# Second attention: value products for three steps at a time, row maxima carried by DMA, PSUM areas split 3 and 3

## The diff under test

Value products are issued for three steps together (HOLD), at a lag of three steps in place of two; there are 24 exponential buffers (12 before) and 6 sum buffers (2 before), the latter moved to memory that the first attention has left. All sums but every other one of the last chunk are GpSimd's. The maxima reach the query matrix by two DMAs a chunk instead of three small TensorE products and a ScalarE copy, with queries taken in steps of three for the units. From unit 20 on the units use three PSUM banks (0, 1, 3) and the scores three (4, 5, 6). The number of units in each step, and the place of the copy of the sums, are moved too.

```diff
@@ -64,16 +64,17 @@
 GROUP = 3
 STEPS = JT // GROUP
 NK = NCH * B * STEPS
-SUM_DVE = 5
-EX = 12
-O_LAG = 2
+EX = 24
+ES = 6
+HOLD = 3
+O_LAG = 3
 UNITS = 15
 
 
-UNITS_AT, UNITS_AHEAD = [2, 2, 3, 3, 2, 3], 5
-PARTS_AT, ROW_AT = 4, 5
-
-COPY_AT, TOQ_AT, BACK_AT = 1, 3, 4
+UNITS_AT, UNITS_AHEAD = [3, 3, 1, 3, 4, 1], 5
+PARTS_AT = 4
+
+COPY_AT, TOQ_AT, BACK_AT = 9, 3, 4
 MAXU = [(0, 512), (512, 512), (1024, 512), (1536, 512), (2048, 256)]
 
 
@@ -132,6 +133,7 @@
         negi = put("negi", [SR, SR], F32R, reserve(4 * SR))
         gt = [put(f"gt{b}", [KT, BL, P], F32, reserve(4 * BL * P)) for b in range(B)]
         mst, wh = [], []
+        o_mst = at["p"]
         for b in range(B):
             mst.append(put(f"mst{b}", [P, HL + 2, TW, HH, WL], F32R, reserve(4 * (HL + 2) * ROW)))
             wh.append(put(f"wh{b}", [P, 3, L], F32R, reserve(12 * L)))
@@ -200,9 +202,9 @@
         assert o <= o_u + 4 * 7 * N
         o = o_p
         ex = put("ex", [P, EX, CH], F32, o); o += 4 * EX * CH
-        es = put("es", [P, 2, CH], F32, o); o += 8 * CH
-        fin = put("fin", [P, CH], F32, o); o += 4 * CH
-        onorm = put("onorm", [P, IT, C], F32, o); o += 4 * IT * C
+        es = put("es", [P, ES, CH], F32, o_mst)
+        fin = put("fin", [P, CH], F32, o_mst + 4 * ES * CH)
+        onorm = put("onorm", [P, IT, C], F32, o_mst + 4 * (ES + 1) * CH)
         res = put("res", [B * C, 2, CH], F32, o); o += 8 * CH
         assert o <= o_r
 
@@ -234,8 +236,7 @@
         rz = small[:, 100:118]
         mx = small[:, 120:150].rearrange("p (k t u) -> p k t u", k=2, t=IT)
         mrow = small[:, 152:158].rearrange("p (k t) -> p k t", k=2)
-        mhl = small[:, 160:172].rearrange("p (k t j) -> p k t j", k=2, t=IT)
-        mhr = small[:, 176:182].rearrange("p (k t) -> p k t", k=2)
+        mhl = small[:, 160:172].rearrange("p (k j t) -> p k j t", k=2, t=IT)
         rz2 = small[:, 186:189]
         bd6 = small[0:B * C, 184:185]
 
...
@@ -328,9 +329,20 @@
                         sp.dma_start(prob[WL:P, gi % 2, 0, 1:HS + 1], src[0:P - WL]).then_inc(S[f"halo_lo{gi % 2}"], 16)
                 if gi == 1:
                     more_match_rows(1)
+            def maxima_to_rows(n):
+
+                b, c = divmod(n, NCH)
+                sp.wait_ge(S["m_parts"], n + 1)
+                for j in range(2):
+                    sp.dma_start(qst[b][96 + j:97 + j, CH * c:CH * c + CH].bitcast(F32), mhl[:, n % 2, j]).then_inc(S["m_row"], 16)
+
+            maxima_to_rows(0)
+            maxima_to_rows(1)
             for b in range(B):
                 for c in range(NCH):
                     n = NCH * b + c
+                    if n + 2 < NCH * B:
+                        maxima_to_rows(n + 2)
                     sp.wait_ge(S["o_done"], n + 1)
                     sp.dma_start(out_d[b].rearrange("c h w -> c (h w)")[:, CH * c:CH * c + CH],
                                  res[C * b:C * b + C, n % 2]).then_inc(S[f"out_done{n % 2}"], 16)
@@ -439,10 +451,10 @@
                 if sum_on_dve(step):
                     continue
                 k = GROUP * step
-                if step >= 2:
-                    pool.wait_ge(S["o_mm"], step - 1)
+                if step >= ES:
+                    pool.wait_ge(S["o_mm"], (step - ES) // HOLD + 1)
                 pool.wait_ge(S["s_exp"], k + 2)
-                v = es[:, step % 2]
+                v = es[:, step % ES]
                 own(nc.gpsimd.tensor_tensor(v, ex[:, k % EX], ex[:, (k + 1) % EX], ALU.add))
                 own.wait()
                 pool.wait_ge(S["s_exp"], k + 3)
@@ -677,20 +689,12 @@
                 b, c = divmod(n, NCH)
                 t, u = divmod(i, 5)
                 k = 15 * n + i
-                if k >= 2:
-                    pe.wait_ge(S["a_max"], k - 1)
-                q0 = CH * c + P * t
-                mm(ps[:, k % 2, 0:MAXU[u][1]], qst[b][0:96, q0:q0 + P], kst[b][0:96, MAXU[u][0]:MAXU[u][0] + MAXU[u][1]],
+                if k == UNITS + UNITS_AHEAD:
+                    pe.wait_ge(S["proj_done"], 2 * NCH * B)
+                if last_unit_in_bank(k) >= 0:
+                    pe.wait_ge(S["a_max"], last_unit_in_bank(k) + 1)
+                mm(ps[:, unit_bank(k), 0:MAXU[u][1]], qst[b][0:96, CH * c + t:CH * (c + 1) + t - 2:IT], kst[b][0:96, MAXU[u][0]:MAXU[u][0] + MAXU[u][1]],
                    start=True, stop=True).then_inc(S["a_mm"], 1)
-
-            def max_row(n):
-
-                pe.wait_ge(S["m_parts"], n + 1)
-                if n:
-                    pe.wait_ge(S["m_row"], n)
-                for t in range(IT):
-                    last = mm(ps[96:98, 2, P * t:P * t + P], mhl[:, n % 2, t], wt("ident"), start=True, stop=True)
-                last.then_inc(S["m_mm"], 1)
 
             def sums_to_queries(n):
 
@@ -715,55 +719,54 @@
                 b, c = divmod(n, NCH)
                 k = JT * n + j
                 if j == 0:
-                    pe.wait_ge(S["m_row"], n + 1)
+                    pe.wait_ge(S["m_row"], 32 * (n + 1))
                 if k == 0:
                     pe.wait_ge(S["proj_done"], 2 * NCH * B)
-                if k >= 4:
-                    pe.wait_ge(S["s_exp"], k - 3)
-                mm(ps[:, 3 + k % 4, 0:CH], kst[b][:, P * j:P * j + P], qst[b][:, CH * c:CH * c + CH],
+                if k >= 3:
+                    pe.wait_ge(S["s_exp"], k - 2)
+                mm(ps[:, 4 + k % 3, 0:CH], kst[b][:, P * j:P * j + P], qst[b][:, CH * c:CH * c + CH],
                    start=True, stop=True).then_inc(S["s_mm"], 1)
 
             def weighted_sums(k):
 
                 n, s = divmod(k, STEPS)
-                pe.wait_ge(S["s_exp"], GROUP * (k + 1))
-                on_dve = sum(sum_on_dve(i) for i in range(k + 1))
-                if sum_on_dve(k):
+                pe.wait_ge(S["s_exp"], GROUP * (k + HOLD))
+                on_dve = sum(sum_on_dve(i) for i in range(k + HOLD))
+                if on_dve:
                     pe.wait_ge(S["ex_sum_dve"], on_dve)
-                else:
-                    pe.wait_ge(S["ex_sum"], k + 1 - on_dve)
+                pe.wait_ge(S["ex_sum"], k + HOLD - on_dve)
                 if k == 0:
                     pe.wait_ge(S["v_copied"], 3)
                 if s == 0 and n:
                     pe.wait_ge(S["o_copied"], n)
-                for f in range(GROUP):
-                    mm(ps[32 * f:32 * f + 32, 7, 0:CH], vst[n // NCH][:, GROUP * s + f], ex[:, (GROUP * k + f) % EX],
-                       start=(s == 0), stop=(s == STEPS - 1))
-                mm(ps[96:128, 7, 0:CH], wt("ones")[:, 0:C], es[:, k % 2], start=(s == 0),
-                   stop=(s == STEPS - 1)).then_inc(S["o_mm"], 1)
+                for h in range(HOLD):
+                    for f in range(GROUP):
+                        mm(ps[32 * f:32 * f + 32, 7, 0:CH], vst[n // NCH][:, GROUP * (s + h) + f],
+                           ex[:, (GROUP * (k + h) + f) % EX], start=(s + h == 0), stop=(s + h == STEPS - 1))
+                    last = mm(ps[96:128, 7, 0:CH], wt("ones")[:, 0:C], es[:, (k + h) % ES], start=(s + h == 0),
+                              stop=(s + h == STEPS - 1))
+                last.then_inc(S["o_mm"], 1)
 
             for n in range(-1, NCH * B + 1):
                 for s in range(STEPS):
                     units = [divmod(u, UNITS) for u in unit_range(n, s)]
-                    if s == ROW_AT and n + 1 < NCH * B:
-                        max_row(n + 1)
-                    if units:
-                        max_scores(*units[0])
+                    first = units[:-3] if n < 0 or len(units) > 3 else []
+                    for unit in first:
+                        max_scores(*unit)
                     if n < 0:
                         for m in second_projections(s):
                             project(m)
                     if 0 <= n < NCH * B:
                         for f in range(GROUP):
                             scores(n, GROUP * s + f)
-                    for unit in units[1:2]:
+                    for unit in units[len(first):]:
                         max_scores(*unit)
                     if n < 0:
                         for m in second_projections(s - 1) if s else []:
                             subtract_high(m)
-                    if 0 <= STEPS * n + s - O_LAG < NK:
-                        weighted_sums(STEPS * n + s - O_LAG)
-                    for unit in units[2:]:
-                        max_scores(*unit)
+                    k = STEPS * n + s - O_LAG
+                    if k % HOLD == HOLD - 1 and 0 < k < NK:
+                        weighted_sums(k - HOLD + 1)
                     if n < 0 and s == 0:
                         values(16)
                         values(17)
@@ -790,7 +793,7 @@
 
             def sums_copy(n):
 
-                act.wait_ge(S["o_mm"], STEPS * (n + 1))
+                act.wait_ge(S["o_mm"], STEPS // HOLD * (n + 1))
                 if n:
                     act.wait_ge(S["ot_mm"], n)
```

(46 more changed lines are left out.)

## The program it belongs to

```python
def _L1_conv_ref(x, Wq, bq, Wk, bk, Wv, bv):
    b, c, h, w = x.shape                     # 2, 32, 48, 48
    n = h * w                                # 2304
    q = _conv1x1(x, Wq, bq).reshape(b, c, n)
    k = _conv1x1(x, Wk, bk).reshape(b, c, n)
    v = _conv1x1(x, Wv, bv).reshape(b, c, n)
    scores = jnp.einsum('bci,bcj->bij', q, k)
    attn = jax.nn.softmax(scores, axis=-1)
    out = jnp.einsum('bcj,bij->bci', v, attn)
    return out.reshape(b, c, h, w)
...
x = x + _L0_conv_ref(_gn(x), ...)   # first attention, over patches; the change does not touch it
x = x + _L1_conv_ref(_gn(x), ...)   # second attention
```

## Baseline

| | |
|---|---|
| median of three runs | 424.75 us (419.8 to 425.32) |
| profiled execution | 425.41 us, span 423.6 us |
| TensorE matmul busy | 376.9 us, 89% |
| VectorE busy | 320.8 us, 76% |
| ScalarE busy | 265.1 us, 63% |
| GpSimd busy | 232.3 us, 55% |
| from 290 to 390 us, in stretches of 20 us | TensorE 18.64 to 19.32, VectorE 16.81 to 17.31, ScalarE 10.40 to 12.42, GpSimd 12.68 to 15.15 us busy |

### Its profile

The page is one execution under the profiler, slowest core; times in us unless marked ns, Lnnn a source line. Parts: engine busy times, 40 slices in busy tenths (PEclk is TensorE's granted clock), DMA queues, the critical chain, the costliest instruction groups (busy, mean ns, idle before and its releaser), DMA issues.

```text
span 423.6 us, 7269 instructions
## 1 busy us (share of the span) xinstructions
PE 376.9 (89%) x2480; PEld 269.1 (64%) x2480; DVE 320.8 (76%) x581; ACT 265.1 (63%) x606; POOL 232.3 (55%) x223
## 2 busy tenths in 40 slices
PE   3799996898999998776899899999999999999995
PEld 3687985798978898753566544554554555455442
DVE  4659349988889888786766656888988888898832
ACT  2565567798977898853465835556555555655572
POOL 3162557666765556543200165686677668667851
PEclk9699999999999999999986959999999999999998
DMA  4003410551010101000000000000000000000000
GB/s 139 0 2 39 75 49 1 96 67 49 2 50 2 50 0 51 2 0 0 2 0 0 2 0 2 7 2 5 6 5 2 7 5 2 5 6 5 2 5 11
DMA packets 3444, 7.95 MB, mean 19 GB/s; under 512 B 784, under 2 KB 1424, under 8 KB 3248
## 3 DMA queue, kind: packets, MB, share of 16 engines
q1 hardware_dynamic: 3264, 7.35, 8.2%
q10 hardware_dynamic: 144, 0.14, 0.1%
HBM read 1.47 MB, written 0.59 MB: 5 GB/s over the span
## 4 chain that ended last, share of the span: by engine, by line
PE 56%; DVE 20%; ACT 8%; POOL 7%; issue 6%; DMA 1%; SPq 0%; ACTq 0%; DVEq 0%; POOLq 0%
PE ps L740 11%; PE ps L683 11%; PE ps L723 7%; PE ps L620 4%; PE ps L582 4%; POOL rsum L427 3%; PE ps L607 3%; POOL prob L402 3%; DVE es L1249 3%; ACT yt L899 3%; DVE small L1228 3%; PE ps L594 2%; DVE yb L1137 2%; DVE small L1160 2%; PE ps L710 2%
## 5 line engine op out<-in xcount | busy, mean ns | idle before, releaser
L1228 DVE TENSOR_REDUCE small<-ps 128x1 f32<-128x512 f32 (+1 forms) x180 | 109.7, 633 | 36.2 <-PE ps L683 35.7
L984 ACT ACTIVATE ex<-ps 128x384 f32<-128x384 f32 x216 | 91.4, 494 | 61.3 <-PE ps L723 61.1
L446 POOL TENSOR_TENSOR es<-ex 128x384 f32<-128x384 f32 x58 | 60.3, 1040 | 83.1 <-PE ps L742 49.1
L683 PE MATMUL ps<-kst,qst 96*128 96x512 f32 (+1 forms) x180 | 76.6, 450 | 1.6 <-DVE small L1228 1.3
L427 POOL TENSOR_TENSOR rsum<-rsum,prob 128x576 f32<-128x576 f32 x36 | 50.3, 1397 | 35.6 <-DVE rsum L1182 35.6
L740 PE MATMUL ps<-ex,vst 128*32 128x384 f32 x432 | 62.9, 512 | 7.7 <-DVE es L1249 7.4
L683 PEld LDWEIGHTS ps<-kst,qst 96*128 96x128 f32 x180 | 34.3, 201 | 44.8 <-DVE small L1228 30.4
L449 POOL TENSOR_TENSOR es<-es,ex 128x384 f32<-128x384 f32 x58 | 60.2, 1039 | 4.5
L742 PE MATMUL ps<-es,wts 128*32 128x384 f32 x144 | 61.9, 513 | 0.0
L723 PE MATMUL ps<-qst,kst 98*128 98x384 f32 x216 | 52.5, 352 | 1.8 <-ACT qst L973 1.8
L607 PE MATMUL ps<-yb,gt 120*128 120x120 f32 (+2 forms) x360 | 47.7, 279 | 1.8 <-ACT gt L833 1.4
(11 more groups left out here) (149 smaller groups left out, 593.8 us busy)
## 6 DMA issues: line engine op xcount, KB each, us to landing
prob<-prob SPq DMA_DIRECT2D x12, 252.0 KB, 2.8
mrest<-mst SPq DMA_DIRECT2D x6, 144.0 KB, 5.7
mst<-mst SPq DMA_DIRECT2D x4, 192.0 KB, 4.6
x<-in_x SPq DMA_DIRECT2D x2, 288.0 KB, 4.4
out<-res SPq DMA_DIRECT2D x12, 48.0 KB, 1.5
wts<-in_w SPq DMA_DIRECT2D x1, 512.0 KB, 5.5
wh<-wl SPq DMA_DIRECT2D x4, 108.0 KB, 3.3
wrst<-wl SPq DMA_DIRECT2D x6, 36.0 KB, 2.7
```

Of the source, the lines that this page charges most:

```text
L446: own(nc.gpsimd.tensor_tensor(v, ex[:, k % EX], ex[:, (k + 1) % EX], ALU.add))
L683: mm(ps[:, k % 2, 0:MAXU[u][1]], qst[b][0:96, q0:q0 + P], kst[b][0:96, MAXU[u][0]:MAXU[u][0] + MAXU[u][1]], start=True, stop=True).then_in ...
L984: A(ex[:, k % EX], ps[:, 3 + k % 4, 0:CH], ACT.Exp).then_inc(S["s_exp"], 1)
L1228: V.reduce_max(mx[:, n % 2, t, u:u + 1], ps[:, k % 2, 0:MAXU[u][1]], AX.X).then_inc(S["a_max"], 1)
```

## Timing with the edit

Slower: a run takes 8.5% more time than it did.

The changed kernel takes 459.01 us (457.72 to 461.17) against 423.71 us of the kernel before in the same comparison: a ratio of 1.0853, 95% interval 1.0764 to 1.0942. It is slower by 35 us, where 410 us was forecast. The profiled execution has a span of 457.4 us.

The account below looks back on a forecast made before the run. With TensorE setting the pace and three engines near 12 to 13 us, a chunk takes 13.2 us: 1.5 us saved in eleven chunks, 16.5 us, less 2 us; 424.75 - 14.5 is about 410 us, range 402 to 419 us.

Parts of the forecast that it names:

- VectorE "stays under that with its small work.": Second attention, each chunk: VectorE's 15 maxima take 9.5 us and, with its small work, stay under GpSimd's 12.3 us.
- Three engines near 12 to 13 us a chunk mesh to 13.2 us: Second attention: TensorE, GpSimd and VectorE mesh imperfectly, so a chunk falls from 14.73 to 13.2 us, 1.5 us saved.
- TensorE alone would come to 13.1 us: Second attention: without the addition wait, with cheaper products and fewer VectorE waits, TensorE needs about 13.1 us a chunk.
- Two entries into narrow matmuls in place of six save about 0.5 us: Weighted sums of a chunk: grouping three steps leaves two entries of 0.13 us in place of six, saving about 0.5 us.
- VectorE's addition leaves the chain, 0.7 us a chunk: Step before the weighted sums: TensorE's wait for VectorE's addition, 0.7 us a chunk, goes away as sums move to GpSimd.
- 2 us against it for a longer tail and the first maxima: Kernel's end and first maxima's DMA: products held for three steps and that DMA cost an estimated 2 us in all.
- The way to the other side, late DMAs and too few score areas: Chunk starts: late maxima DMAs and ScalarE starved by three score areas lose 1.5 us a chunk, about 426 us; slower 0.08.

## Afterwards

### Why the prediction was wrong

The forecast was 410 us, faster by some 3.5%; the kernel got slower, 459.01 us against 423.71 us.

**The main cause.** Two tiny VectorE instructions came to run beside GpSimd's additions of exponentials, and the new order put TensorE right behind them. Once a chunk (384 queries, in six steps) VectorE splits the maxima into a high and a low part: a reduction, a cast and a subtraction of three numbers a partition. In the changed kernel the cast and the subtraction take 0.82 and 0.91 us, and in ten of the twelve chunks each ends 0.01 to 0.03 us behind an addition on GpSimd. Before the change the cast was held already (0.69 us), but the subtraction took 0.156 us: it fell into a gap of 0.67 us in which GpSimd waited for a sum buffer. It is the meeting with an addition that counts, and not that all sums are GpSimd's: with the products after each step, and all else as changed, the cast took 0.34 us and the subtraction 0.16 us.

TensorE computes the scores for the maxima in units, one matmul into one PSUM area each. Step 4 of a chunk now has four units for three areas; the fourth needs the area of the first, whose maximum VectorE takes only behind the parts. TensorE works in order, so scores and products wait as well: 1.96 us idle in a chunk, and then TensorE's clock is at 1.2 GHz for 3 to 7 us. With the parts replaced by a single reduction (the low part left at zero) and all else as changed the kernel took 423.04 us, 36 us less than the changed one.

The Trainium skill, page "SBUF — State Buffer", section "Who interferes with whom", says that a VectorE instruction with two SBUF inputs contends with a GpSimd instruction that reads SBUF, that a cast can contend as well under conditions on its operands, that a reduction never does, and that the later of two instructions waits for the whole of the other. The trace agrees: 0.91 and 0.82 us for the subtraction and the cast beside additions, 0.16 us for the reduction beside one.

**How the 36 us divide.** With eight matmuls that nobody reads filling TensorE's wait the clock stayed at 2.4 GHz and the kernel took 443.81 us: 459.0 - 443.8 = 15 us is the lower clock, and 443.8 - 423.0 = 21 us the parts' time in TensorE's way. By chunk, from one copy of the sums to the next: 18.07 us as changed, 16.12 us with the clock held, 14.33 us with the single reduction, and 14.79 us before the change. The last step, 16.12 - 14.33 = 1.79 us, is as long as the cast and the subtraction on the chain of waits, 1.78 us (323.88 to 325.66 us). The Trainium skill, page "TensorE: Matmul & The Clock Gate", section "Part 1: The HAM clock gate", has the lower clock as the default, which activity releases. The trace agrees: the granted clock fell to 0.50 after 1.96 us without a matmul, and stayed at 1.00 where matmuls filled the gap.

Step by step:

- *VectorE "stays under that with its small work."* This is the step that failed. It set VectorE's busy time against GpSimd's 12.3 us a chunk, and that held: 11.1 us. But it gave the small work neither the time that it takes beside a busy GpSimd, nor its place ahead of a unit: 1.73 us for the cast and the subtraction, 1.96 us of idle TensorE, and the lower clock behind that. The sum had no term for any of the three. The trace of before already had a warning: a cast of three numbers a partition at 0.69 us, beside a subtraction of as few at 0.156 us.
- *Three engines near 12 to 13 us a chunk mesh to 13.2 us.* Too good even without the stall: 14.33 us with the single reduction. In a group of three steps TensorE gives VectorE no unit for over 2 us (VectorE idle for 2.6 us), and then waits for it in turn (1.90 us on the chain). Products of one step in each group, with all else changed, gave 424.67 us, a chunk of 14.59 us. GpSimd was not the limit: six sums of 2.04 us are 12.24 us.
- *TensorE alone would come to 13.1 us.* Not seen: with the single reduction TensorE was busy for 13.97 of the 14.31 us of a chunk, before for 14.05 of 14.73 us. One cost was left out: taking the queries in steps of three, a weight load for a unit takes 0.253 us where it took 0.187 us, 15 times a chunk. What that adds to the time, beside matmuls as it often runs, was not tried.
- *Two entries into narrow matmuls in place of six save about 0.5 us.* The mechanism held for the products: at full clock a group of three steps takes 0.45 + 5 x 0.32 = 2.05 us, where three single steps took 3 x 0.77 = 2.31 us. It is not found again in TensorE's busy time, though (13.97 us a chunk against 14.05 us).
- *VectorE's addition leaves the chain, 0.7 us a chunk.* It did.
- *2 us against it for a longer tail and the first maxima.* The tail did not grow (5.4 us from the last copy of the sums to the end, 5.8 before), but the first chunk's sums were copied at 267.04 us, before at 262.44 us. These 4.6 us lie ahead of the steady chunks; the granted clock from 230 to 250 us was 0.50 (0.81 before). At least 3.5 us of them stayed in the five other traces (first copy at 265.9 to 269.4 us). What causes them was not tried.
- *The way to the other side, late DMAs and too few score areas.* The direction came out, by another way: with four areas for the scores and two for the units it got slower still, 476.48 us. The DMAs were issued 8 us ahead of the scores that need them and took about 2 us to land. They became a wait (0.88 us a chunk, 436.15 us in all) only when the parts were put behind the units of step 4.

No single part of the change can be charged with the loss alone. Products after each step gave 424.67 us, the old placing of the units 431.89 us, the single reduction in place of the parts 423.04 us: each breaks the same meeting of VectorE's long parts with a TensorE that has nothing else to do.

### What to carry to other kernels

When work is moved to GpSimd, look through VectorE's rows for small instructions with two SBUF inputs and for casts and copies, and allow for each to last until the GpSimd instruction beside it ends (here additions of 1.0 us held a cast and a subtraction for up to 0.9 us); then see which engine stands behind them in order. An engine's busy time below the period says nothing of that. Where TensorE must wait, find other work to put ahead of the waiting matmul, since the clock that it loses there can cost nearly as much as the wait (here 15 us beside 21 us).

### What the runs showed that was not expected

- After one idle stretch of 1.96 us a chunk the granted clock fell from 1.00 to 0.50; it stayed there for about 7 us in every third chunk and for about half as long in the others, and so two chunks of 17.7 us come between two of 19.3 us. In the runs where TensorE's wait at this place was 0.43 or 0.54 us the clock stayed at 1.00.
- Work that nobody reads made the kernel faster: eight small matmuls a chunk, 1.94 us, gave 15 us back.
- A cast and a subtraction of three numbers a partition vary from 0.16 to 1.01 us, by what GpSimd does at that moment (1.01 us for the cast in the second chunk of the kernel before, beside an addition of as long).
